# Every second adjacency tile of a two-layer graph network loaded through ScalarE's DMA queue

**Trace summary.** One profiled execution on the slowest core, in us unless ns is written; L12 is line 12 of the kernel. 1 busy time (PEld: TensorE's weight loads), 2 busy tenths in 40 slices (PEclk: granted clock), 3 DMA queues, 4 the chain that ended last, 5 costly groups with the idle time before them and its releaser, 6 DMA issues.

```text
span 839.3 us, 13498 instructions; the slowest of 8 cores (830.2 to 839.3 us)
## 1 busy us (share of the span) xinstructions
PE 651.8 (78%) x5358; PEld 544.9 (65%) x5358; DVE 563.8 (67%) x1137; ACT 267.1 (32%) x465; POOL 29.0 (3%) x28
## 2 busy tenths in 40 slices
PE   3697686766769888797888878877776879877886
PEld 2586574544548777686776767766665758766675
DVE  5587947666776766666676666756656567667667
ACT  4484306969920301203030120301202031223354
POOL 0006400000010000000000000000000000000000
PEclk9899698999999999999999999999999999999999
DMA  8999999999999999999999999999999999999991
GB/s 253 269 341 316 316 334 348 338 344 341 312 346 345 343 333 340 341 347 331 343 339 347 337 336 341 344 333 342 346 339 332 346 344 332 335 344 340 332 343 45
DMA packets 40334, 274.35 MB, mean 327 GB/s; under 512 B 4304, under 2 KB 5328, under 8 KB 7632
## 3 DMA queue, kind: packets, MB, share of 16 engines
q1 hardware_dynamic: 40272, 273.50, 96.3%
HBM read 272.96 MB, written 0.52 MB: 326 GB/s over the span
## 4 chain that ended last, share of the span: by engine, by line
DMA 70%; DVE 14%; ACT 6%; PE 5%; issue 4%; SPq 1%; DVEq 0%; ACTq 0%
DMA adj_in<-in_adj 70%; DVE eq L625 7%; PE agg_ps L858 3%; DVE xs L656 3%; ACT gt L394 2%; DVE stats L662 1%; ACT y L426 1%; ACT L394 1%; PE side_ps L840 1%; ACT L436 0%; SPq L319 0%; DVE stats L558 0%; ACT normed L372 0%; PE strip_ps L832 0%; DVE scale_deg L652 0%
## 5 line engine op out<-in xcount | busy, mean ns | idle before, releaser
L858 PE MATMUL agg_ps<-h,eq 128*128 128x257 f16 x4096 | 514.3, 281 | 158.9 <-DVE eq L625 153.8
L858 PEld LDWEIGHTS agg_ps<-h,eq 128*128 128x128 f16 x4096 | 399.4, 100 | 260.7 <-DVE eq L625 183.3
L625 DVE TENSOR_SCALAR eq<-adj_in 128x2048 f16<-128x2048 int32 (+1 forms) x258 | 315.9, 1227 | 222.5 <-DMA adj_in<-in_adj 219.7
L405 ACT ACTIVATE agg_raw<-agg_ps 128x257 f32<-128x257 f32 x63 | 23.4, 385 | 346.1 <-PE agg_ps L858 344.7
L889 PE MATMUL strip_ps<-y,prob 128*128 128x129 f32 x1024 | 125.1, 275 | 2.6 <-DVE prob L729 1.5
L889 PEld LDWEIGHTS strip_ps<-y,prob 128*128 128x128 f32 x1024 | 119.6, 192 | 4.2 <-issue 1.8
L729 DVE SCALAR_TENSOR_TENSOR prob<-r_row,g_col,mask 128x1024 f32<-128x1024 f32 (+1 forms) x66 | 82.5, 1252 | 2.9 <-issue 0.7
L394 ACT ACTIVATE gt<-adj_in,cst 128x2048 uint8<-128x2048 int32 x32 | 62.5, 1995 | 32.0 <-DMA adj_in<-in_adj 31.9
L656 DVE SCALAR_TENSOR_TENSOR xs<-agg_raw,scale_deg,xs 128x128 f32<-128x128 f32 x126 | 40.8, 379 | 1.5
L417 ACT ACTIVATE rstd<-mean_var,cst 128x4 f32<-128x4 f32 (+2 forms) x22 | 6.5, 296 | 110.1 <-DVE mean_var L665 110.1
L426 ACT ACTIVATE y<-xs,shift,rstd 128x128 f32<-128x128 f32 x63 | 26.5, 484 | 22.7 <-DVE shift L568 22.6
(11 more groups left out here) (90 smaller groups left out, 196.0 us busy)
## 6 DMA issues: line engine op xcount, KB each, us to landing
adj_in<-in_adj SPq DMA_DIRECT2D x255, 1024.0 KB, 17.1
xs<-in_x SPq DMA_DIRECT2D x1, 2048.0 KB, 17.3
xs<-in_x SPq DMA_DIRECT2D x2, 512.0 KB, 6.1
xs<-in_x SPq DMA_DIRECT2D x1, 1024.0 KB, 10.2
adj_in<-in_adj SPq DMA_DIRECT2D x2, 512.0 KB, 14.0
out_rows<-adj_in SPq DMA_DIRECT2D x2, 192.0 KB, 1.9
a_s<-in_a SPq DMA_DIRECT2D x2, 64.0 KB, 16.5
out_rows<-adj_in SPq DMA_DIRECT2D x1, 128.0 KB, 2.0
```

Source lines behind the costliest of these rows:

```text
L405: nc.scalar.activation(agg_raw[:, k, :], agg_ps[:, bank_of(p, k), 0:HW], ACT.Copy).then_inc(agg_taken, 1)
L625: nc.vector.tensor_scalar(eq[:, g % EQ_RING, part], adj_in[:, g % ADJ_RING, part], 1.0, None, ALU.is_equal).then_inc(eq_made, 1)
L858: mm = nc.tensor.matmul(agg_ps[:, bank_of(p, i), 0:HW], eq[:, g % EQ_RING, k * width + i * P:k * width + (i + 1) * P], h[:, s * columns + ...
```

**Timings so far.**

| | before |
|---|---|
| time, median of 3 | 845.95 us (843.9 to 847.0) |
| span of the profiled execution, slowest core (core 6) | 839.3 us |
| spans of the eight cores | 830.2 to 839.3 us |
| TensorE, VectorE, ScalarE busy | 78%, 67%, 32% of the span |
| bytes moved by DMA, mean rate | 274.35 MB, 327 GB/s |
| queue of the adjacency tiles: share of 16 DMA engines | 96.3% |
| chain that ended last: DMA into `adj_in` | 70% |

**Reference program.**

```python
def reference(x, adj, W0, b0, W1, a):          # x 8192x128 f32, adj 8192x8192 int32
    h = relu(layernorm(x))
    m = (adj == 1)
    x = x + (m @ h) / rowsum(m) @ W0.T + b0
    h = relu(layernorm(x))[...]
    wh = h @ W1
    e = leaky_relu(wh @ a[:128] + (wh @ a[128:]).T, 0.2)
    e = where(adj > 0, e, -9e15)
    return x + elu(softmax(e, axis=-1) @ wh)
```

**Patch.** From tile 22 to tile 254, the tiles with an odd number (23, 25, ..., 253: 116 of 256) are no longer issued by SyncE. ScalarE issues them, in step `g - 6` of its own program, behind the `gate` of that step and ahead of all its other work of it; it waits for the same `eq_made` and `gt_made` as SyncE did. Destinations, slots and sizes stay.

```diff
@@ -292,6 +292,10 @@
+        def by_act(g):
+            return g % 2 == 1 and CHUNKS + ADJ_RING <= g < STEPS - 1
@@ -311,6 +315,8 @@
             for g in range(STEPS):
+                if by_act(g):
+                    continue
                 if g >= ADJ_RING:
                     eq_wait(sp, g - ADJ_RING)
@@ -393,6 +399,13 @@
+            def load_adj(g):
+                eq_wait(act, g - ADJ_RING)
+                if own_steps_upto(g - ADJ_RING):
+                    act.wait_ge(gt_made, own_steps_upto(g - ADJ_RING))
+                act.dma_start(adj_in[:, g % ADJ_RING], adj[g]).then_inc(adj_loaded[g % ADJ_RING], 16)
@@ -508,6 +521,8 @@
                     if step0[p] + s in OWN_STEPS:
                         gate(step0[p] + s)
+                    if by_act(step0[p] + s + ADJ_RING):
+                        load_adj(step0[p] + s + ADJ_RING)
                     if s == 0:
                         take_sums(p - 1)
```

**Outcome.** Change in run time: +0.54%.

| | before | after |
|---|---|---|
| time, median (lowest to highest of 4 runs) | 844.92 us (843.0 to 847.0) | 850.08 us (848.49 to 850.76) |
| ratio to before, 95% interval | 1 | 1.0054 (1.0039 to 1.0068) |
| span of the profiled execution, slowest core | 839.3 us | 848.7 us |

The change makes the kernel 0.5% slower, about 5 us. The two profiled executions differ by more, 9.4 us. The one of before was a quick one: its 8 KB packets took 382.4 and 383.4 ns on average in steps 64 to 128 and 128 to 192, against 383.9 to 385.1 ns in five later traces with one queue there. So the traces are used here for where time went, and the ratios for how much.

A forecast was written before the change was run, and what follows sets the result against it. The prediction took the tile transfers on the 16 DMA engines to bound the kernel. Nothing came off that path and the moved issues and lateness cost nothing: 846 + 0 + 0 = 846 us, range 840 to 855 us.

The forecast's parts named there:

- The likeliest case: Whole kernel: time within 0.5% of before, forecast 846 us; chance 0.53.
- That the transfers bound the kernel, and two queues land as many tiles per microsecond: Tile transfers: 16 DMA engines always busy at 343 and 333 GB/s; two queues leave tiles landed per microsecond the same.
- the faster rival: Tile loads: one queue, not engines or memory, limits 3.06 us per tile; 1% more rate gives 838 us; chance 0.17.
- That 116 issues of 0.328 us on a mostly idle engine add 0 us to the path: ScalarE: 38 us of moved issues on an engine idle for two thirds of the span, 0 us on the path.
- That over 14 us of tiles are queued, so lateness costs nothing: Across a change of parts: a load goes out 0.54 us late, at no cost behind over 14 us of queued tiles.
- That at the end the transfers run out before 820 us, as before: End of the kernel: transfers run out before 820 us, as before, with share 0.83 from 810 us on.
- The slower rival: Tiles land together or misordered: 3.06 us lost in each of five changes of parts, 861 us; chance 0.30.

**Why the prediction was right in mid-kernel and wrong in the gate stage and at the end.**

The prediction said 846 us in a range of 840 to 855 us, most likely no change. The kernel took 850.08 us against 844.92 us, ratio 1.0054 (1.0039 to 1.0068). The range held the time, but it held by its width: two losses that the prediction had put at nothing together came to less than its upper margin. The likeliest case, within 0.5%, did not come by the median, and the interval lies on both sides of 0.5%.

**The main cause.** Most of the 5 us is lost in the gate stage, steps 32 to 63 of 256, where ScalarE reads every tile (its `gate`) as well as VectorE, and a slot of the ring comes free only when both have read it. A load in ScalarE's program delays the gates behind it, slots come back later, and the DMA engines run short of loads; how much of this the second queue adds is open. With the new loads kept up to tile 69 only (24 of 116) the kernel took 1.0042 (1.0026 to 1.0057) of before, and its DMA engines idled 3.35 us in these steps against 0.58 us before; the changed kernel's idled 2.94 us. The rest is lost at the very end: with only tiles 241 to 253 (7 loads) on ScalarE the kernel took 1.0020 (1.0004 to 1.0035), and the time from the last byte to the end of the program grew from 15.7 us to 18.1 us. Between the two, the change costs nothing that can be measured: with 85 loads on ScalarE, tiles 70 to 239, it took 0.9997 (0.9985 to 1.0009). The two parts sum to 1.0062, which the interval of the whole contains.

**That the transfers bound the kernel, and two queues land as many tiles per microsecond: right where the ring is full.** In two windows of mid-kernel the engines' share was 1.00 and 1.01 after the change and 1.01 in both before it, and the kernel with ScalarE's loads in tiles 70 to 239 only was no slower. The Trainium skill says of such queues ("DMA: Bandwidth & Descriptors", section "Issuing engines are not separate DMA queues") that transfers issued by different engines run on the same 16 DMA engines and interleave. This case's traces agree: no rate was gained, 329 and 330 GB/s against 343 and 333 GB/s in these windows, and the two queues together took 95.8% of the engines' span where the one queue had taken 96.3%. So the faster rival, that one queue was the limit (838 us), did not come either.

**That 116 issues of 0.328 us on a mostly idle engine add 0 us to the path: the step that failed.** It was taken from ScalarE's idle share over the whole span (32% busy), and from a change of parts in mid-kernel. In the gate stage ScalarE is nowhere near idle: before the change it ran nine gates without a pause in a stretch of 17.15 us, one each 1.91 us, and a slot is not free before its gate. After the change two gates and a load took 4.42 us, 0.6 us more than two gates, for the issue (0.33 us) and the wait on its own gate ahead of it. When the same time was put into ScalarE at the same 24 steps, with all loads left in SyncE's one queue, the engines idled 1.35 us and the kernel took 1.0020 (0.9997 to 1.0044), on a slower chip. When ScalarE issued all loads from tile 22 on, through one queue, they idled 3.65 us and it took 1.0049 (1.0029 to 1.0068).

**That over 14 us of tiles are queued, so lateness costs nothing: right in mid-kernel, wrong in the gate stage.** In the gate stage slots are handed back late already before the change: the tiles issued in steps 48 to 63 land 12.2 us after their issue (median), not 17.1 us, so the ring has less to give. Two queues may take a part of what is left. Two tiles are in transfer at once, so bytes of a tile that nobody can use yet fill a slot. When a conversion started in steps 90 to 208, packets worth 2.7 tiles had been started from the tile to be converted on, this one included, against 2.0 before the change. The Trainium skill has the rule ("DMA: Bandwidth & Descriptors", section "Queues, rings and completion order"): each DMA engine goes round the queues that have work, packet by packet. The trace agrees with it in the landings: before the change tiles land in order, 2.3 us apart or more, while after it ScalarE's first tile, 23, lands 0.4 to 2.3 us ahead of tile 22, which SyncE had issued before it, on every core. How the loss of this stage (0.42% of 845 us, 3.5 us) divides between ScalarE's time and the second queue is not settled: of the added idle time, 3.35 - 0.58 = 2.8 us, ScalarE's time alone brought 1.35 - 0.58 = 0.8 us, but that trace is from a slower chip, whose slower packets hide by an estimate 1.2 us of idle time, and by the times it is 0.20% of 0.42%, with intervals that overlap. With only the five loads in steps 49 to 57 on ScalarE the kernel took 1.0002 (0.9987 to 1.0017), so the loss is not a fixed price of 0.6 us for each load.

**That at the end the transfers run out before 820 us, as before: wrong.** Even before the change the last bytes moved after 823.0 us, though few after 820 us (share 0.04), and what counts is what is left to do behind them. The time from the last landing to the end of the program rose from 15.7 us to 17.2 us (mean of eight cores; 15.1 to 16.1 us and 17.0 to 17.5 us core by core). Tile 255, from the one queue, shares the engines with the odd tiles of the other, so tile 253 lands 3.6 us before the last byte instead of 5.2 us, and tile 251 9.0 us instead of 10.8 us, and more of their conversion and sums is left behind it. In all three kernels with two queues at the end this time was 17.2 to 18.1 us, in all seven with one queue there 15.4 to 15.7 us.

**The slower rival** was tiles landing together or out of order, priced at 861 us. Pairs that land together are seen at the end. The whole loss is a third of the rival's price, and most of it falls in the gate stage, which the rival did not name. It had placed the loss at the changes of parts, and no loss was measured over tiles 70 to 239, which hold most of them.

**What to carry to other kernels.**

An engine's idle share over the span says nothing of the stage in which it is the one that hands back the buffers: before giving it loads to issue, read its timeline there, and count the issue and the wait ahead of it at each load. With transfers bound by their rate, as here, a second queue brought no rate. It makes two tiles land late where one landed early; here that was free while the ring was full, cost 1.5 us behind the last byte, and possibly some more where the ring was low. If loads must move, move them in the stretch in between.

**What the runs showed of the hardware.**

- Of the 8 KB packets in mid-kernel 60% took exactly 309 ns, and one in ten 589 ns or more, with eight cores loading; the mean, 384 ns, is what sets 340 GB/s per core. In stretches between steps 64 and 240 the mean was 383.7 to 386.3 ns in the kernel with ScalarE's loads in tiles 70 to 239 only, 385.3 to 387.7 ns in the changed one, and 382.4 to 385.6 ns in kernels with one queue there (387.0 to 388.6 ns on a slower chip). The first of these took the time of before, so no cost of that size is borne out.
- A load on ScalarE costs its program 0.6 us when gates stand close before and after it, nearly twice its issue of 0.334 us.
- Three kernels with all loads in SyncE's queue, whose ScalarE was held for 0, 0.3 and 0.6 us at each of the same 24 steps, idled the engines 0.58, 0.49 and 1.35 us in the gate stage (the last on a slower chip): the ring of six slots took up the small hold wholly, as far as the idle time shows, and the larger one in part.
